# The turn between two decoder layers: four row gathers ahead of the norm instead of sixteen, and three loads issued behind gathers

**Profile.** How to read it: one execution, slowest core, us unless ns; L and a number is a source line. 1 busy time by engine, 2 the same in 40 slices (tenths; PEclk the granted TensorE clock), 3 DMA queues, 4 the chain that set the end, 5 groups by cost and what they waited for, 6 DMA issues and landing times.

```text
span 1035.7 us, 13345 instructions
## 1 busy us (share of the span) xinstructions
PE 795.4 (77%) x5074; PEld 488.3 (47%) x5075; DVE 414.5 (40%) x1056; ACT 300.8 (29%) x547; POOL 125.2 (12%) x146
## 2 busy tenths in 40 slices
PE   0578989888888569880787989899898979737870
PEld 0344565554554435550345456555645553425650
DVE  0355456567353442221134543654554452330102
ACT  0313423323303123330132134214412420305550
POOL 2121011212111010004100000101000100110006
PEclk9989999999898879995687957996997795668995
DMA  9300000000021011115000000100100010001112
GB/s 364 130 1 22 2 21 2 12 22 1 12 83 52 1 36 35 41 54 200 10 1 1 1 1 2 42 1 12 43 0 2 11 42 0 11 11 46 41 35 81
DMA packets 21298, 38.42 MB, mean 37 GB/s; under 512 B 2368, under 2 KB 14784, under 8 KB 20224
## 3 DMA queue, kind: packets, MB, share of 16 engines
q1 hardware_dynamic: 18768, 27.23, 7.7%
q10 hardware_dynamic: 432, 6.29, 1.6%
q0 software_dynamic: 2048, 4.20, 1.4%
HBM read 29.58 MB, written 7.86 MB: 36 GB/s over the span
## 4 chain that ended last, share of the span: by engine, by line
PE 67%; DVE 13%; issue 8%; ACT 6%; DMA 4%; POOL 1%; SPq 0%; ACTq 0%; another core or an unknown queue 0%; DVEq 0%; POOLq 0%
PE ps L274 7%; PE ps L818 7%; PE ps L831 5%; PE ps L1213 5%; PE ps L1498 5%; PE ps L1479 4%; DVE neg_max L1059 3%; PE ps L864 3%; PE ps L1228 3%; DMA sorted_x<-zeros 2%; PE ps L1482 2%; PE ps L874 2%; DVE am L1358 2%; PE ps L1238 2%; PE ps L1183 2%
## 5 line engine op out<-in xcount | busy, mean ns | idle before, releaser
L1059 DVE TENSOR_REDUCE neg_max<-ps 128x4 f32<-128x1024 f32 x64 | 78.4, 1226 | 97.7 <-PE ps L818 97.5
L274 PE MATMUL ps<-cst 128*128 128x512 f32 x158 | 91.5, 700 | 3.5 <-DVE neg_max L1059 2.7
L1358 DVE SCALAR_TENSOR_TENSOR am<-ps,cst 128x768 f32<-128x768 f32 x64 | 61.2, 956 | 81.9 <-PE ps L1213 76.3
L1213 PE MATMUL ps<-qa,ka 32*128 32x256 f32 (+1 forms) x512 | 75.9, 426 | 10.2 <-DVE am L1358 9.6
L1302 ACT ACTIVATE w<-am 128x768 f32<-128x768 f32 x64 | 53.8, 841 | 84.8 <-DVE am L1358 69.7
L1213 PEld LDWEIGHTS ps<-qa,ka 32*128 32x128 f32 x512 | 57.4, 238 | 37.8 <-DVE am L1358 20.7
L279 PE MATMUL ps<-cst,xn_all 128*128 128x128 f32 x80 | 16.4, 314 | 58.0 <-issue 33.2
L1414 POOL DMA_INDIRECT sorted_x<-xn_all,pos x32 | 32.5, 1015 | 212.6 <-DVE pos L386 205.2
L831 PE MATMUL ps<-qs,gla_own 32*128 32x256 f32 x256 | 49.3, 534 | 8.9 <-DVE neg_max L1059 5.3
L1498 PE MATMUL ps<-w,pT 128*128 x384 | 48.8, 279 | 8.6 <-ACT pT L1545 6.6
L1421 POOL DMA_INDIRECT xn_all<-sorted_y,pos x32 | 30.9, 965 | 198.0 <-DMA sorted_y<-pT 188.8
(11 more groups left out here) (245 smaller groups left out, 1302.4 us busy)
## 6 DMA issues: line engine op xcount, KB each, us to landing
w<-in_w ACTq DMA_DIRECT2D x3, 2048.0 KB, 7.9
w<-in_w SPq DMA_DIRECT2D x1, 4096.0 KB, 21.3
pT<-sorted_x SPq DMA_DIRECT2D x12, 256.0 KB, 2.7
sorted_y<-pT SPq DMA_DIRECT2D x24, 128.0 KB, 1.8
ctxT<-in_ctxT SPq DMA_DIRECT2D x4, 512.0 KB, 4.3
gla_own<-in_keys SPq DMA_DIRECT2D x4, 512.0 KB, 4.2
qe_bd<-in_values SPq DMA_DIRECT2D x4, 512.0 KB, 3.9
sorted_x<-zeros SPq DMA_DIRECT2D x1, 1536.0 KB, 24.7
```

What stands on the lines that cost most here:

```text
L274: pe.matmul(bank(b), ident, cst[:, 0:QN], start=True, stop=True)
L1059: v.tensor_reduce(neg_max[:, 2 * b:2 * b + 2, h0:h0 + 2].rearrange("p t j -> p j t"), ps[:, p:p + 2, :].rearrange("p j (t k) -> p j t k", ...
L1213: i = pe.matmul(bank(jj)[:, to], ka[r:r + STRIP, g, b * T + lo:b * T + lo + P], qa[r:r + STRIP, g, b * T + lo:(b + 1) * T], start=True, st ...
L1358: v.scalar_tensor_tensor(out[:, :, 0:3 * P], ps[:, 0:2, 0:3 * P], -CLIP, C("clip_mask").unsqueeze(1).broadcast_to([P, 2, 3 * P]), ALU.max, ...
```

**Old kernel.**

- median of 3 runs: 1032.96 us (1032.05 to 1033.17)
- the profiled execution's own time: 1037.44 us
- its span, first to last recorded instruction: 1035.7 us
- TensorE matmul busy: 795.4 us, 77% of the span
- VectorE, ScalarE, GpSimd busy: 414.5 us (40%), 300.8 us (29%), 125.2 us (12%)
- bytes moved by DMA: 38.42 MB

**Task.**

```python
x = x + gated_linear_attention(layernorm(x))                 # layer 0
x = x + cross_attention_0(context, layernorm(x))
x = x + prob * expert[argmax](layernorm(x))                  # silu(a) * g, 512 hidden
x = x + latent_attention(layernorm(x))                       # layer 1, causal, rotary part
x = x + cross_attention_1(context, layernorm(x))
x = x + prob * expert[argmax](layernorm(x))                  # relu, 512 hidden, biases
```

**Patch.** Three things are moved, and one wait is put elsewhere.

- POOL issues only group 0's four gathers first, then the norm of group 0, and then the other twelve gathers (`other_rows`).
- SP issues the loads of group 0's keys and values only once group 0's rows have landed (`gathered0`).
- ACT issues the two loads of expert weights within the first attention group, at a due time just ahead of the first exponential, and only once the last group's rows have landed (`next_weights`, semaphore `gathered3`).
- DVE's wait for its own sum (`x_next`) stands ahead of the statistics that read it, instead of at the end of `dve_combine`; at the kernel's end it is gone, since SP waits for the sum itself.

```diff
             dve_combine(v, q, 0)
             yield at(-6)
+            v.wait_ge(S("x_next"), q + 1)
             dve_ln_stats(v, "a", QUADS + q, q)
...
             v.tensor_tensor(xb, y, xb, ALU.add).then_inc(S("x_next"), 1)
-            v.wait_ge(S("x_next"), q + layer * QUADS + 1)
...
-        def pool_gather(g, layer):
-            for s in range(2):
-                g.wait_ge(S("y_out%d" % s), 16 * ((layer + 1) * TURNS + 1))
-            for t in range(TILES):
+        def pool_gather(g, layer, quads):
+            if quads[0] == 0:
+                for s in range(2):
+                    g.wait_ge(S("y_out%d" % s), 16 * ((layer + 1) * TURNS + 1))
+            for t in range(quads[0] * QT, (quads[-1] + 1) * QT):
...
             sp.wait_ge(S("y_ps"), SLOTS)
+            sp.wait_ge(S("gathered0"), 16 * QT)
             sp_context(sp, 0)
...
-            pool_gather(g, 0)
-            alternate(*[pool_mla(g, q) for q in range(QUADS)], *[pool_xattn(g, q, 1) for q in range(QUADS)])
+            pool_gather(g, 0, [0])
+
+            def other_rows():
+                yield m_at(0)(0)
+                pool_gather(g, 0, range(1, QUADS))
+
+            alternate(other_rows(), *[pool_mla(g, q) for q in range(QUADS)], *[pool_xattn(g, q, 1) for q in range(QUADS)])
...
-            a.wait_ge(S("y_ps"), SLOTS)
-            a.dma_start(w1b, A["w1_1"]).then_inc(S("w_in"), 16)
-            a.dma_start(w2b, A["w2_1"]).then_inc(S("w_in"), 16)
...
+            def next_weights():
+                yield m_at(0)(20)
+                a.wait_ge(S("y_ps"), SLOTS)
+                a.wait_ge(S("gathered%d" % (QUADS - 1)), 16 * QT)
+                a.dma_start(w1b, A["w1_1"]).then_inc(S("w_in"), 16)
+                a.dma_start(w2b, A["w2_1"]).then_inc(S("w_in"), 16)
+
+            alternate(next_weights(), *[act_mla(a, q) for q in range(QUADS)], *[act_xattn(a, q, 1) for q in range(QUADS)])
```

More of the change, by code:

```diff
@@ L1628, in _ @@
             pool_scatter(g, QUADS - 1, QUADS - 1)
-            pool_gather(g, 0)
-            alternate(*[pool_mla(g, q) for q in range(QUADS)], *[pool_xattn(g, q, 1) for q in range(QUADS)])
+            pool_gather(g, 0, [0])
[3 more added lines that the diff above has]
+            alternate(other_rows(), *[pool_mla(g, q) for q in range(QUADS)], *[pool_xattn(g, q, 1) for q in range(QUADS)])
             pool_scatter(g, 2 * QUADS - 1, QUADS - 1)
-            pool_gather(g, 1)
+            pool_gather(g, 1, range(QUADS))
         @block.scalar
@@ L1653, in _ @@
             a.preload_act_table_set(LN_EXP)
-            a.wait_ge(S("y_ps"), SLOTS)
-            a.dma_start(w1b, A["w1_1"]).then_inc(S("w_in"), 16)
-            a.dma_start(w2b, A["w2_1"]).then_inc(S("w_in"), 16)
             a.wait_ge(S("late_in"), 32)
-            alternate(*[act_mla(a, q) for q in range(QUADS)], *[act_xattn(a, q, 1) for q in range(QUADS)])
+            def next_weights():
[5 more added lines that the diff above has]
+            alternate(next_weights(), *[act_mla(a, q) for q in range(QUADS)], *[act_xattn(a, q, 1) for q in range(QUADS)])
             act_probs(a, 1)
```

**Outcome.** Run time went down by 2.3%.

| | before | after |
|---|---|---|
| median, runs side by side (4 of each) | 1032.51 us (1030.04 to 1033.17) | 1008.62 us (1007.90 to 1012.17) |
| the profiled execution's own time; span | 1037.44; 1035.7 us | 1007.9; 1006.1 us |
| TensorE matmul busy | 795.4 us, 77% | 788.6 us, 78% |

The ratio is 0.9773 with a 95% interval of 0.9749 to 0.9796. The kernel became faster by 23.4 us (21.1 to 25.9); 1011.4 was forecast, and a gain of 21.6. Ratios leave out executions that lie more than 1.5% above the fastest one of the same kernel; medians and ranges keep them.

A forecast was written before the change was run, and what follows sets the result against it. The turn from expert stage to attention was taken to be bounded by a late write, then POOL's gather order: 10.9 + 10.7 = 21.6 us, so 1032.96 - 21.6 = 1011.4 us, range 1006.5 to 1017.

The forecast's parts named there:

- What bounds the turn: PE's 33.20 us hole between expert stage and layer 1's attention: bounded by a late write, then POOL's order.
- Term 1: Last result write of the expert stage: with the loads issued later it lands in 1.8 us, not 12.7; saves 10.9 us.
- Term 2: POOL's norm of group 0 ahead of twelve gathers: it starts once statistics end, at 485.02 instead of 495.75; saves 10.7 us.
- The turn: From expert stage to layer 1's attention: 10.9 + 10.7 = 21.6 us saved, PE's hole falling to 11.6 us.
- ACT's wait: ACT's weight loads wait for the twelfth gather ahead of the first exponential: cost nothing, cover 5.4 us.
- The slower rivals: Slow gathers hold ACT's first exponential: by 3.5 us, 1014.9 us, chance 0.08; or for long, 1037.6 us, chance 0.02.
- The row against the change: A POOL gather issued while DVE took statistics needed 1.09 us, not 0.94; twelve now run beside DVE's attention work.
- Keys, values, weights at nothing: SP's and ACT's later loads in layer 1's attention: landed well before they are read, so they cost nothing.
- The clock: TensorE's clock behind the hole: chain keeps its length, taken as nothing, with 5 us allowed either way.

The follow-up runs named there:

- weights_early: Changed kernel with only ACT's two loads of expert weights issued early again, as before the change; 1018.98 us (one run).
- the two halves: Two kernels with half the change each: loads late but sixteen gathers ahead of the norm, ratio to before 0.9857; POOL's new order but loads early, 0.9859.
- keys_early: Changed kernel with only SP's two loads of keys and values issued early again, as before the change; 1011.77 us (one run).
- twelve_more: Changed kernel with twelve useless gathers put ahead of the twelve behind the norm, ACT's loads waiting for them too; ratio 0.9888.
- warm12: Changed kernel with twelve more identity matmuls of 512 columns in PE's hole, nothing in the gaps behind; ratio 0.9771.
- tilewise: Changed kernel with twelve identity matmuls in the hole, the gaps filled, and group 0 combined tile by tile as gathers land; median 1009.68 us, ratio 0.9739.
- before_again: The kernel before the change, unaltered, profiled once more; its execution took 1381.11 us at a granted clock of 0.548 on average.
- t1_loads_only: Changed kernel with all four loads still late but all sixteen gathers back ahead of the norm; ratio to before 0.9857.

**Why the prediction was right.**

- **What bounds the turn** was read rightly: a late write, then POOL's order. Each half undone brings back its own part (24.6 and 24.4 us).
- **Term 1**, 10.9 us: 13.59 us from the last copy to the first gather became 2.99, that is 10.6. The write lands in 2.1 and not in 1.8. The cause, ACT's loads, is shown by weights_early (one run) and by the two halves; that SP's loads have to move too was assumed, and keys_early shows no effect of them on the write.
- **Term 2**, 10.7 us: 14.84 us from the combine to the normed rows became 4.18, that is 10.66. The gathers up to the combine kept their time, 6.41 and 6.46.
- **The turn**: 21.6 forecast, 21.2 measured. 0.3 of the rest is the write's landing; the other 0.1 is the 0.05 of the gathers and the 0.09 until POOL's norm starts behind the statistics, which was left out.
- **ACT's wait**: a cover of 5.4 us forecast, 5.5 measured. The reckoning holds, but the agreement is in part luck: the two loads were issued in 0.83 us and not in 1.8, and the first exponential came 0.9 us sooner behind the normed rows than it was taken to (23.07 and not 24.01), and the two cancel. The twelve gathers went at (487.27 - 473.28) / 11 = 1.27 us; only the first took longer, 1.07. The slower rivals asked for 1.75 and didn't come; twelve_more shows that their price was rightly worked out, as far as the wait goes.
- **The row against the change**, the gather of 1.09 us, was put beside DVE's statistics only: it began while DVE still added group 0's rows (483.00 to 483.69). At the end of the kernel before, where no statistics follow, the gathers that begin within that addition took 1.08, 1.02 and 1.12 us.
- **Keys, values, weights at nothing**: the keys and values landed 4.5 and 5.0 us after their issue at 468.88 and 469.55, with no wait behind them on the chain; the two weight loads took 8.1 and 12.6 us from their issue and are first read far later.
- **The clock**, left at nothing with 5 us of play: from the opening of group 0 to the first exponential it became 20.5 instead of 21.6. The whole gain of 23.4 us is 2.2 more than the turn's 21.2. The interval, 21.1 to 25.9, would allow for the turn alone; if there is more, it lies in stretches that the change doesn't touch, and medians don't tell in which. That it came to so little was not foreseen: a single stage, group 3's, moved by 6.8 us between executions.

The forecast of 1011.4 us missed 1008.62 by 2.8. The median of before was 0.45 lower beside the change (1032.51), the medians lie 2.7 us further apart than the turn explains (23.9 and 21.2), and the turn gave 0.4 less. What the working missed was no term but an offer: the half-speed stretch behind the hole was seen and let stand, and identity matmuls in the hole and the gaps buy it back (4.0 us).

**What to carry to other kernels.**

Ahead of a small write that somebody waits for, keep large loads out of the DMA engines, and look at each load by itself: what held this one for 11 us were 4 MB on another queue, issued at the same time, while 1 MB behind it on its own queue did no harm. Put on an in-order engine first what the next stage's first piece needs, up to the point where another engine is late, and move the rest behind it together with whoever waits for it, with the cover written down in us. When a hole in TensorE's work is as short as it gets, fill it and the gaps behind it, and look whether the clock stands: with 2.1 us of the hole left and the gaps empty nothing was gained (warm12), and with 1.24 us left the clock fell too (tilewise).

**What was not expected of the hardware.**

- The 128 KB write took 12.8 us beside two loads of 2 MB, and ended 0.2 us after the second of them; at 417 GB/s its bytes alone are 0.3 us.
- A stage of the same instructions took one of two lengths, 156.9 or 163.7 us, each repeated within 0.1 us over five kernels; only twelve_more (153.0) and tilewise (155.3) differ. The longer one goes with a lower granted clock at two places (0.50 for 0.84, and 0.63 for 0.85). The 6.8 us between them are more than a quarter of the whole change, and must not be put down to an edit.
- DVE's norm of 4 tiles takes 1.25 us in all runs in which a gather is issued beside it, and 1.11 where none is (before, before_again, t1_loads_only).
